# The start of a two-tile matmul head: theta by one row, a row tile loaded in two pieces, tile 1's turn moved behind tile 0's passes, and the layer norm moved under the turn of row tile 2

**Trace summary.** How to read it: one execution, slowest core, us unless ns; L and a number is a source line. 1 busy time by engine, 2 the same in 40 slices (tenths; PEclk the granted TensorE clock), 3 DMA queues, 4 the chain that set the end, 5 groups by cost and what they waited for, 6 DMA issues and landing times.

```text
span 238.4 us, 3414 instructions
## 1 busy us (share of the span) xinstructions
PE 233.1 (98%) x1194; PEld 198.0 (83%) x1194; DVE 190.2 (80%) x319; ACT 90.7 (38%) x192; POOL 68.0 (29%) x75
## 2 busy tenths in 40 slices
PE   6999999999999999999999999999999999999995
PEld 6888888878898889889889888988988988886794
DVE  1597979999925979978879979969987997939585
ACT  3796795395518026043426226224222622020000
POOL 3000005610023700000000681465167055452642
PEclk9999999999999999999999999999999999999999
DMA  5988804653992833999547302101000000000010
GB/s 186 423 323 302 185 22 131 163 100 110 344 340 79 240 123 95 298 259 270 108 138 190 59 22 78 15 22 33 0 22 16 7 10 19 14 11 11 21 66 20
DMA packets 23703, 29.06 MB, mean 122 GB/s; under 512 B 14635, under 2 KB 19042, under 8 KB 23690
## 3 DMA queue, kind: packets, MB, share of 16 engines
q1 hardware_dynamic: 22170, 27.11, 38.7%
q0 software_dynamic: 1520, 1.79, 3.0%
HBM read 28.18 MB, written 0.71 MB: 121 GB/s over the span
## 4 chain that ended last, share of the span: by engine, by line
PE 93%; DVE 2%; DMA 2%; ACT 1%; issue 1%; SPq 0%; DVEq 0%; ACTq 0%
PE U L1031 28%; PE U L1032 28%; PE U L1033 28%; PE U L1027 3%; PE U L1026 3%; DMA row_stage<-in_adj_dram 2%; PE T L1005 1%; DVE A_lo L674 1%; PE U L1105 1%; ACT A_hi L488 1%; ACT prod L568 1%; PE U L1013 1%; PE U L1018 1%; PE U L1014 1%; DVE y_out L885 0%
## 5 line engine op out<-in xcount | busy, mean ns | idle before, releaser
L1031 PE MATMUL U<-A_hi,L_lo 128*128 128x512 f32 (+5 forms) x331 | 119.9, 363 | 0.2 <-ACT prod L568 0.2
L1032 PE MATMUL U<-A_lo,L_hi 128*128 128x512 f32 (+5 forms) x331 | 119.6, 362 | 0.0
L1033 PE MATMUL U<-A_hi,L_hi 128*128 128x512 f32 (+5 forms) x331 | 119.6, 362 | 0.0
L1031 PEld LDWEIGHTS U<-A_hi,L_lo 128*128 128x128 f32 (+1 forms) x331 | 60.7, 183 | 10.7 <-ACT prod L568 0.4
L1032 PEld LDWEIGHTS U<-A_lo,L_hi 128*128 128x128 f32 (+1 forms) x331 | 60.6, 183 | 10.1
L1033 PEld LDWEIGHTS U<-A_hi,L_hi 128*128 128x128 f32 (+1 forms) x331 | 60.5, 183 | 10.2
L461 POOL DMA_INDIRECT scrap<-g_scratch,scrap x24 | 26.4, 1102 | 87.5 <-DVE scrap L906 78.6
L506 ACT ACTIVATE LT<-LT,s 128x128 f32<-128x128 f32 x80 | 24.3, 389 | 35.8 <-DVE LT L723 35.8
L461 POOL DMA_INDIRECT h<-g_scratch,scrap x20 | 23.5, 1175 | 14.5 <-DVE scrap L906 9.6
L568 ACT ACTIVATE prod<-U 128x1354 f32<-128x1354 f32 (+1 forms) x10 | 13.0, 1298 | 36.2 <-PE U L1027 29.0
L827 DVE CUSTOM_DVE_ANT_0 prod<-prod,vec_bc 128x1354 f32<-128x1354 f32 (+1 forms) x15 | 23.3, 1554 | 2.2 <-DMA prod<-in_adj_dram 1.6
(11 more groups left out here) (153 smaller groups left out, 186.8 us busy)
## 6 DMA issues: line engine op xcount, KB each, us to landing
prod<-in_adj_dram SPq DMA_DIRECT2D x19, 677.0 KB, 5.5
row_stage<-in_adj_dram SPq DMA_DIRECT2D x32, 160.0 KB, 4.7
vec_bc<-vec_scratch SPq DMA_DIRECT2D x3, 677.0 KB, 3.9
row_stage<-in_adj_dram SPq DMA_DIRECT2D x2, 677.0 KB, 5.1
V<-in_adj_dram SPq DMA_DIRECT2D x2, 677.0 KB
prod<-in_adj_dram SPq DMA_DIRECT2D x2, 338.5 KB
row_stage<-in_adj_dram SPq DMA_DIRECT2D x32, 16.0 KB
scrap<-g_scratch,scrap POOLq DMA_INDIRECT x24, 2.4
```

The source lines that it names most:

```text
L1031: mm.matmul(o, lo, A_hi[:, k, c0:c1], start=(k == 0), stop=False)
L1032: mm.matmul(o, hi, A_lo[:, k, c0:c1], start=False, stop=False)
L1033: return mm.matmul(o, hi, A_hi[:, k, c0:c1], start=False, stop=False)
```

**Old kernel.**

| what | value |
|---|---|
| time, median of 3 runs | 240.2 us (240.11 to 240.53) |
| the profiled execution's own time | 240.17 us |
| its span in the trace | 238.4 us |
| TensorE (PE) busy | 233.1 us, 98% |
| VectorE (DVE) busy | 190.2 us, 80% |
| ScalarE (ACT) busy | 90.7 us, 38% |
| GpSimd (POOL) busy | 68.0 us, 29% |
| PE's share of the chain that ended last | 93% |
| granted TensorE clock over the span | 1.00 |

**Reference program.**

```python
h = jnp.maximum(_layernorm(x, axis=-1), 0.0)
# in _L0_gnn_ref(h, adj, theta, W, b, 4):
S = _laplacian(A)            # A * dinv[:, None] * dinv[None, :], dinv = 1/sqrt(row sum)
S = _poly(S, theta)          # I + t0 S + t1 S @ S, with t = sigmoid(theta)
S = _laplacian(S)
rank = jnp.argsort(jnp.argsort(-S, axis=-1), axis=-1)
mask = jnp.where(rank < k, 1.0, 0.0)
S = S * mask
return x0 + (S @ h) @ W.T + b    # x0 is the x that came in
```

**Change tried.** Theta is loaded as one row by ScalarE's queue and spread over the partitions by a matmul with a column of ones, into the area of T that the turn of row tile 1 writes later. Row tile 0 is loaded in two pieces, columns 0 to 805 and 806 to 1353: ScalarE sums the first piece, VectorE the second, and the scale of block 0 comes from one addition and multiplication and one reciprocal. VectorE instead of ScalarE makes the scaled first block of both head rows, and its high part, straight from PSUM. TensorE turns row tile 1 after two of the passes of block 0, and six keep_busy matmuls stand before the first turn instead of eight. From block 1 on the passes are ordered high times high, low times high, high times low over both head rows, and the last two blocks are done for row 0, then for row 1. The layer norm's mean stands just before the turn of row tile 2, and its variance and root stand behind the turn; its maximum with zero moves into the copy of the turned h.

```diff
+    SPLIT = 806
...
-        th = sb("th", [P, 2])
+        th, ones, th_one = V[0:1, P:P + 2], V[0:1, 0:P], V[0:1, P + 2:P + 4]
...
         def _(sp):
-            def load_head(m):
-                sp.dma_start(row_stage[:, m, 0:N], full_tiles(adj)[:, m, :]).then_inc(stage_in[m], 16)
+            def load_head(m, c0, c1, signal):
+                sp.dma_start(row_stage[:, m, c0:c1], full_tiles(adj)[:, m, c0:c1]).then_inc(signal, 16)
...
-            sp.dma_start(th[:, :], theta.partition_broadcast(P)).then_inc(theta_in, 16)
-            load_head(0)
-            load_head(1)
+            load_head(0, 0, SPLIT, first_cols_in)
+            load_head(0, SPLIT, N, stage_in[0])
+            load_head(1, 0, N, stage_in[1])
             for n in range(MV1):
...
             nc.gpsimd.tensor_tensor(h[:, :, :], xc, xc, ALU.mult).then_inc(ln_centered, 1)
-            nc.gpsimd.tensor_scalar(xc, xc, 0.0, None, ALU.max).then_inc(ln_step, 1)
+            pool.wait_ge(ln_rstd, 1)
+            nc.gpsimd.tensor_tensor(h[:, :, :], xc, rstd_bc, ALU.mult).then_inc(h_ready, 1)
             pool.wait_ge(small_in, 48)
...
                                     b_bc[:, :].unsqueeze(1).to_broadcast([P, NT, F]), ALU.add).then_inc(xb_ready, 1)
-            pool.wait_ge(ln_step, 2)
-            pool.wait_ge(ln_rstd, 1)
-            nc.gpsimd.tensor_tensor(h[:, :, :], xc, rstd_bc, ALU.mult).then_inc(h_ready, 1)
...
         def _(act):
+            act.dma_start(th[0:1, :], theta.unsqueeze(0)).then_inc(theta_in, 16)
             act.wait_ge(cleared, 1)
             nc.scalar.activation(zv[:, :], zv[:, :], ACT.Exp)
+            def first_row_sum():
+                act.wait_ge(first_cols_in, 16)
+                nc.scalar.activation(A_hi[:, 0, 0:SPLIT], row_stage[:, 0, 0:SPLIT], ACT.Copy,
+                                     accum_out=deg_begun[:, :]).then_inc(sum_begun, 1)
+                act.wait_ge(stage_in[0], stage_count(0))
+                nc.scalar.activation(A_hi[:, 0, SPLIT:N], row_stage[:, 0, SPLIT:N], ACT.Copy).then_inc(deg_ready, 1)
...
-            def head_scale(k, m0, m1):
+            def head_block(k, m0, high_to):
                 kr = lanes(k)
-                nc.scalar.activation(head_LT[0:kr, k % 4, m0:m1, :], T[0:kr, m0:m1, (k % 4) * P:(k % 4 + 1) * P],
+                turned = T[0:kr, :, (k % 4) * P:(k % 4 + 1) * P]
+                if k == 1:
+                    act.wait_ge(own_scaled, 1)
+                nc.scalar.activation(L_hi[0:kr, m0:high_to, k * P:(k + 1) * P], turned[:, m0:high_to, :],
+                                     ACT.Copy, scale=s[0:kr, k:k + 1]).then_inc(hd_Lhi, 1)
+                if k == 1:
+                    act.wait_ge(own_high, 3)
+                nc.scalar.activation(head_LT[0:kr, k % 4, m0:HEAD, :], turned[:, m0:HEAD, :],
                                      ACT.Copy, scale=s[0:kr, k:k + 1]).then_inc(hd_scaled, 1)
-            def head_high(k, m0, m1, count):
-                act.wait_ge(hd_scaled, count)
-                kr = lanes(k)
-                nc.scalar.activation(L_hi[0:kr, m0:m1, k * P:(k + 1) * P], head_LT[0:kr, k % 4, m0:m1, :],
-                                     ACT.Copy).then_inc(hd_Lhi, 1)
...
             act.wait_ge(theta_in, 16)
-            nc.scalar.activation(t[:, :], th[:, :], ACT.Exp, scale=-1.0).then_inc(th_exp, 1)
-            row_sum(0)
-            act.wait_ge(T_made, 1)
-            act.wait_ge(s_ready, 1)
-            head_scale(0, 0, 1)
+            nc.scalar.activation(th_one, th[0:1, :], ACT.Exp, scale=-1.0).then_inc(th_exp, 1)
+            first_row_sum()
+            row_sum(1)
             act.wait_ge(T_made, 2)
-            head_scale(0, 1, 2)
-            act.wait_ge(hd_diag, 1)
-            head_high(0, 0, 1, 1)
-            head_high(0, 1, 2, 2)
-            row_sum(1)
             act.wait_ge(s_ready, 2)
-            head_scale(1, 0, 2)
-            act.wait_ge(hd_diag, 2)
-            head_high(1, 0, 2, 3)
+            head_block(1, 0, 1)
             row_sum(2)
...
                     act.wait_ge(hd_Llo, k - 2)
-                head_scale(k, 0, 2)
-                head_high(k, 0, 2, k + 2)
-                if k % 4 == 3:
-                    act.sem_inc(T_used, 1)
+                head_block(k, 0, 2)
                 if k == 7:
                     act.wait_ge(sign_mended, 1)
+                    act.wait_ge(deg_whole, 1)
                     nc.scalar.activation(D[:, :], deg[:, 0:NT], ACT.Sqrt).then_inc(rs_sqrt, 1)
...
+            act.wait_ge(LT_turned, 1)
+            scale_main(LT2, BLK[0]).then_inc(LT2_scaled, 1)
             act.wait_ge(ln_sqrt_in, 1)
             nc.scalar.activation(rstd[:, :], mean[:, :], ACT.Sqrt).then_inc(ln_sqrt, 1)
-            act.wait_ge(LT_turned, 1)
-            scale_main(LT2, BLK[0]).then_inc(LT2_scaled, 1)
-            scale_main(LT2, BLK[1]).then_inc(LT2_scaled, 1)
             act.wait_ge(LT_ready, 1)
             high_L2(0)
+            scale_main(LT2, BLK[1]).then_inc(LT2_scaled, 1)
             scale_main(LT2, range(BLK[2][0], MIX)).then_inc(LT2_scaled, 1)
...
             act.wait_ge(hT_made, 1)
-            nc.scalar.activation(hT, hT_ps, ACT.Copy).then_inc(hT_copied, 1)
+            nc.scalar.activation(hT, hT_ps, ACT.Relu).then_inc(hT_copied, 1)
             nc.scalar.activation(WT_twice, WT_ps, ACT.Copy).then_inc(hT_copied, 1)
...
             v.memset(vec_cols, 0.0)
+            v.memset(ones[:, :], 1.0)
             v.memset(deg[:, :], 1.0).then_inc(cleared, 1)
-            dve.wait_ge(th_exp, 1)
-            v.tensor_scalar_add(t[:, :], t[:, :], 1.0).then_inc(t_part, 1)
+            dve.wait_ge(th_spread, 1)
+            v.tensor_scalar_add(t_inv[:, :], T[:, 1, 0:2], 1.0).then_inc(t_part, 1)
             dve.wait_ge(t_part, 1)
-            v.reciprocal(t[:, :], t[:, :]).then_inc(t_ready, 1)
+            v.reciprocal(t[:, :], t_inv[:, :]).then_inc(t_ready, 1)
             dve.wait_ge(t_ready, 1)
...
             def scale_of(k):
-                dve.wait_ge(deg_ready, k + 1)
+                if k:
+                    dve.wait_ge(deg_ready, k + 1)
+                else:
+                    dve.wait_ge(stage_in[0], stage_count(0))
+                    v.reduce_sum(deg[:, 0:1], row_stage[:, 0, SPLIT:N], AX.X).then_inc(deg_ended, 1)
+                    dve.wait_ge(deg_ended, 1)
                 if k == MIX:
...
                     dve.wait_ge(sign_mended, 1)
-                v.reciprocal(rdeg[:, k:k + 1], deg[:, k:k + 1]).then_inc(rdeg_ready, 1)
-                dve.wait_ge(rdeg_ready, k + 1)
-                v.tensor_scalar(s[:, k:k + 1], rdeg[:, k:k + 1], t[:, 1:2], None, ALU.mult).then_inc(s_ready, 1)
-            def head_diagonal(k, count):
-                dve.wait_ge(hd_scaled, count)
+                if k == 0:
+                    dve.wait_ge(sum_begun, 1)
+                    v.tensor_scalar(s_inv[:, 0:1], deg[:, 0:1], deg_begun[:, :], t_inv[:, 1:2],
+                                    ALU.add, ALU.mult).then_inc(s_inv_ready, 1)
+                else:
+                    v.tensor_scalar(s_inv[:, k:k + 1], deg[:, k:k + 1], t_inv[:, 1:2], None,
+                                    ALU.mult).then_inc(s_inv_ready, 1)
+                dve.wait_ge(s_inv_ready, k + 1)
+                v.reciprocal(s[:, k:k + 1], s_inv[:, k:k + 1]).then_inc(s_ready, 1)
+            def own_block_high(k):
+                dve.wait_ge(T_made, k + 1)
+                dve.wait_ge(s_ready, k + 1)
+                v.scalar_tensor_tensor(L_hi[:, k, k * P:(k + 1) * P], T[:, k, k * P:(k + 1) * P], s[:, k:k + 1],
+                                       t0_ident[:, :], ALU.mult, ALU.add).then_inc(own_high, 1)
+            def first_block():
+                own_block_high(0)
+                v.scalar_tensor_tensor(head_LT[:, 0, 0, :], T[:, 0, 0:P], s[:, 0:1], t0_ident[:, :],
+                                       ALU.mult, ALU.add).then_inc(own_scaled, 1)
+                dve.wait_ge(own_high, 1)
+                dve.wait_ge(own_scaled, 1)
+                v.tensor_tensor(L_lo[:, 0, 0:P], head_LT[:, 0, 0, :], L_hi[:, 0, 0:P].bitcast(f32),
+                                ALU.subtract).then_inc(hd_Llo, 1)
+            def second_block():
+                dve.wait_ge(T_made, 2)
+                v.tensor_scalar(L_hi[:, 1, 0:P], T[:, 1, 0:P], s[:, 0:1], None, ALU.mult).then_inc(own_high, 1)
+                v.tensor_scalar(head_LT[:, 0, 1, :], T[:, 1, 0:P], s[:, 0:1], None, ALU.mult).then_inc(own_scaled, 1)
+                dve.wait_ge(own_high, 2)
+                dve.wait_ge(own_scaled, 2)
+                v.tensor_tensor(L_lo[:, 1, 0:P], head_LT[:, 0, 1, :], L_hi[:, 1, 0:P].bitcast(f32),
+                                ALU.subtract).then_inc(hd_Llo, 1)
+            def head_diagonal(k):
+                dve.wait_ge(hd_scaled, k)
                 v.tensor_tensor(head_LT[:, k, k, :], head_LT[:, k, k, :], t0_ident[:, :], ALU.add).then_inc(hd_diag, 1)
-            def head_low(k, m0, m1, count):
```

(161 more changed lines are left out.)

**Forecast.** TensorE was taken to bound the kernel, so its start and feeding chains count. Block 0 ending 1.3 us earlier plus 0.15 from the copy's wait gave about 1.5 us: 238.7 us predicted, range 237.7 to 239.9.

**After the run.** The edit hardly moved the run time (-0.26%).

| what | before | after |
|---|---|---|
| median | 240.17 us (239.93 to 240.53, 11 runs) | 239.46 us (238.99 to 240.12, 11 runs) |
| ratio | | 0.9974, 95% interval 0.9962 to 0.9987 |
| the profiled execution's own time | 240.17 us | 238.99 us |
| its span | 238.4 us | 237.2 us |
| PE busy | 233.1 us | 231.9 us |

The kernel became 0.7 us faster, about half of the 1.5 us forecast. The profiled execution is at the low end of the eleven and is 1.2 us under before, so two things have to be explained: where this execution lost part of TensorE's lead, and what the others lose beside it.

A forecast was written before the change was run, and what follows sets the result against it.

The forecast's parts named there:

- The wait on the copy ahead of row tile 2: Before row tile 2: TensorE's small wait of 0.16 us on the copy of row tile 0 should go, counted as 0.15.
- The give-back by tile 1's turn and by A_lo: Block 0: tile 1's turn (0.74 us) between useful passes; high times low waits for A_lo (1.56 us on VectorE) until 9.3 us.
- The tail is unchanged: End of the kernel: the change was to gain or lose nothing there.
- The lead should hold: After block 0: later blocks ask for low parts one or two passes later, so the 1.3 us lead stays.
- its way to the other side: Start: TensorE still at slower pace for the turn and block 0; with late row tile 2, 241 us; slower 0.06.

**Why the direction was right and the size was twice too large.**

**What carries the gain.** TensorE is busy for 98% of the span, so the time follows its first useful matmul. The change brought that from 8.97 to 7.38 us, and in the profiled execution of 238.99 us TensorE reached row tile 2 at 49.42 instead of 51.32 us, 1.90 us earlier. This is the main cause of the gain of 0.7 us; that it is not larger is due to a longer end of the program and to executions in which TensorE's pace and a load cost up to 1.1 us. The wait on the copy ahead of row tile 2 was put at 0.15 us and was worth 0.32: TensorE's starts there stood 0.47 us apart before (50.85 and 51.32) and 0.15 after. The gain needs both halves of the change: with the layer norm put back, TensorE waited 0.75 us for the copy ahead of row tile 2 and the kernel took 240.11 us, against 239.42 us on the same chip. With the layer norm's move alone it took 240.65 us, against 240.24 before.

**The start came near the forecast by two errors that offset each other.** The first useful matmul was expected at 7.1 us and came at 7.38. Row tile 0 was expected 0.3 us earlier and was whole 0.9 earlier, by 4.8 us; but from there to the first matmul it took 2.6 us where the forecast had 1.7. The forecast had VectorE's chain as the limit, and it was TensorE itself: still at its slow pace, it turned row tile 0 only from 5.47 us on, behind identity matmuls, and it began the first pass 0.46 us after the high part was ready (6.92), behind identity matmuls again (six records, 1.30 us). Where the warming matmuls had begun at 1.13 instead of 1.62 us and filled the wait for theta, the turn took 0.65 us instead of 1.06, TensorE waited for the high part, and the first matmul stood at 6.89 us. The give-back by tile 1's turn and by A_lo was right: the pass high times low was expected at 9.3 us and came at 9.23. Block 0 ended 1.42 us earlier in the execution of 238.99 us; 1.3 was forecast.

**"The tail is unchanged" failed: 0.4 us.** From the end of VectorE's last operation to the end of the span it took 2.0 us before and 2.4 us after. The move of the layer norm took one operation and its wait from GpSimd's program, and with that GpSimd's two closing semaphore instructions stood 0.45 us apart instead of 0.09. With an idle operation and a wait put in their place they stood 0.08 us apart and the end took 2.05 us. In all eight traces the long end goes with the short program. Its price shows in the layer norm's move alone, where the kernel became 0.4 us slower (ratio 1.0017, 1.0009 to 1.0026) and the trace differs from that of before, up to the last operation, by 0.1 us to the better. In the changed kernel the idle operation, with one operation more on VectorE that clears its column, wins only about 0.2 us at the end: VectorE then waits 0.46 us ahead of the fourth of its last four additions.

Why the length matters is not shown. No transfer of instructions is recorded between the two closing instructions. But in the four traces with the long end, and in no other, an 8 KB transfer on the instruction queue begins 0.7 us behind the second one (at 237.79 us in the execution of 238.99), and the four with the short end have one between 223.5 and 226.2 us that those lack. VectorE's new waits of 0.17 and 0.46 us are followed by such a transfer too, 0.6 to 0.9 us after the operation that waited; the kernel before has neither near its end. This suggests that a wait falls where an engine's program passes from one block of instructions to the next, and that one operation more or less moves that place; no run tried it.

**"The lead should hold" failed in part of the executions: up to 1.1 us.** Two traces of the same changed kernel, of 238.99 and 240.08 us, differ by 1.06 us when row tile 2 begins.

- 0.44 us of it is the pace. The first pass of block 0 took 1.24 us for three matmuls instead of 0.86. The trace's clock record turns to full speed (2.4 GHz) at 7.30 us in the execution of 238.99 us and at 8.29 us in that of 240.08, with the first useful matmul at 7.38 and 7.46; before, it was 6.41 us, well ahead of 8.97. The Trainium skill (TensorE: Matmul & The Clock Gate, Part 1) calls the moment of the rise variable from run to run for one and the same kernel; the two traces agree, 1.0 us apart. The forecast had this as its way to the other side, for all of block 0 and at 241 us; it is one or two passes, in some executions.
- The other 0.6 us is the landing of a row tile of the matrix. ScalarE could begin row tile 10 at 28.93 us in the execution of 238.99 us and at 30.14 in that of 240.08, and block 6 began 0.92 us later. Of these 1.21 us, 0.43 are a later issue of the load, which comes with the slower pace, and 0.78 a slower landing. The forecast looked at the low parts, which had been moved out of the way, and took the loads for granted. A head that runs 1.9 us earlier has come close to them: in the execution of 238.99 us the high part was ready 0.4 us before block 6 began. One execution with the idle GpSimd operation waited 1.8 us for row tiles 8 to 10. From 14 to 34 us the whole row tiles of 677 KB took 3.7 us (median) from issue to landing in the kernel before, 4.5 and 5.4 us in these two executions, and 8.2 us in that one.

**The sum.** In the execution of 238.99 us: 1.90 us of lead at row tile 2, 1.62 left at the last VectorE operation (0.13 went in its new wait; where the rest went is open), 0.4 lost in the end, 1.2 measured. The one of 240.08 us lost nearly all of that. The median lies between, at 0.7. With warming matmuls earlier the kernel took 239.05 us; with that and the idle operation 238.64 us (ratio 0.9928, 0.9916 to 0.9941), the 238.7 us that had been forecast for the change as it stood. That the numbers agree is partly luck, as in that execution row tile 2 began 2.1 us earlier than before, and not 1.45.

**What stays open.** Why the row tiles land late in some executions was not tried. The idle operation alone did not lower the median (239.57 us, spread 238.58 to 241.08), and the one traced execution of it was lost to the loads; what it is worth there by itself is open. Which part of the new start (theta by one row, the load in two pieces, the block made straight from PSUM, the order of the passes) brought how much was not tried.

**What to carry to other kernels.**

When useful work is pulled into the first microseconds, it also meets a TensorE that is not yet at full pace and loads that used to have slack: price the new start in an execution where both are late, and begin the warming matmuls on anything that is ready first. Warming matmuls that stand in TensorE's queue ahead of useful work can also be what it waits for: see whether the first useful matmul waits for its data or for them. A lead is worth what the next stage can take up: here the layer norm had to leave the way of row tile 2's turn, or the copy ahead of it ate 0.75 us. Compare the stretch behind the last operation too, as a change that removes an instruction can lengthen it.

**What the runs showed of the hardware.**

One operation and its wait less on GpSimd, in the middle of the program, set its two closing semaphore instructions 0.45 us apart instead of 0.09. The kernel before with the layer norm's move alone, which includes this, was 0.4 us slower and had lost nothing up to its last operation. With an operation of one column and a wait put into the changed kernel, the gap was 0.08 us again. Six matmul records on the identity took 1.30 us in one execution and 1.49 in another of the same kernel, where the clock record rose 1.0 us later.
